# Macaron layer on eight cores: one weight kept in SBUF across all stages, fewer K and V buffers, PSUM casts on one engine

## The chip, the cores and the metric

The kernel runs on the 8 cores of one Trainium2 chip. Each core works on one of 8 batch entries, with no exchange between cores. The metric is the device time in microseconds of the slowest core.

## The reference

For each batch entry x is 4096 tokens by 1024 features, float32; weights are 1024 by 1024.

```python
def _reference_tuple_inner(x, W_r, W_k, W_v, mu_r, mu_k):      # the FFN
    x_prev = jnp.concatenate([jnp.zeros((B, 1, C), x.dtype), x[:, :-1, :]], axis=1)
    xr = mu_r * x + (1.0 - mu_r) * x_prev
    xk = mu_k * x + (1.0 - mu_k) * x_prev
    r = jax.nn.sigmoid(jnp.einsum('btc,dc->btd', xr, W_r))
    k_act = jnp.square(jax.nn.relu(jnp.einsum('btc,dc->btd', xk, W_k)))
    out = r * jnp.einsum('btc,dc->btd', k_act, W_v)
# attention: one head over all 1024 features, causal
    q, k, v = (jnp.einsum('oi,bsi->bso', w, x) for w in (w_q, w_k, w_v))
    scores = jnp.einsum('bqd,bkd->bqk', q, k) / sqrt(1024), masked causally
    ctx = softmax(scores) @ v
    return jnp.einsum('oi,bsi->bso', w_o, ctx)
# the layer
x = x + 0.5 * FFN(layernorm(x)); x = x + ATTN(layernorm(x)); x = x + 0.5 * FFN(layernorm(x))
```

Both FFNs use the same three weights.

## The kernel before

One program per core goes through five stages with a barrier after each. A small planner (class `G`) takes nodes in program order; a node waits for the last writer of what it reads and for the readers and the writer of what it writes, by names such as `MM0` or `WRT`. Each engine runs its nodes strictly in program order, and so do the two queues that issue DMAs, SP ("sync") and POOL ("gpsimd"). SBUF buffers of a stage are released at its end; the results go through DRAM (`S_x1`, `S_q`, `S_K`, `S_V`, `S_ctx`, `S_x2`) in blocks of 512 tokens, of which there are 8.

- Stage 1a, the first FFN: `prep_weight` brings a weight into SBUF transposed, in 8 steps of a load through the two small buffers `wl` (POOL queue), 8 transposes on TensorE into `pt`, and a copy by ScalarE (line 228). f_wr goes to `wrT`, f_wk to `wkT`, f_wv to `wvT`.
- Stage 1b, `p1b_*`: layer norm, transposes, then `p1b_B`: eight projections of 8 matmuls each for q and eight for K, alternating between the two PSUM banks `mm[0]` and `mm[1]`; each result is cast to bf16 into `qb` or `kbb`, by ScalarE for even `oc` and by VectorE for odd. Then four groups of V matmuls. Between K and V come the statistics of the block after next (`p1b_pre`: VectorE line 237 to 248, ScalarE ln and exp, lines 251 and 254). `p1b_post` of the next block follows: normalisation on VectorE, transposes, four copies by ScalarE (line 282).
- The attention stage. `p2_A(b)` computes the scores of query block b against K blocks 0 to b. Each K block is loaded on SP's queue (1 MB) into one of three buffers `Kb` in turn, and takes 4 groups of 8 matmuls (line 685). The softmax's exponentials are `p2_Aexp`. `p2_Bhalf(b, fh)` is probabilities times V for one half of the columns: for fh = 0 the probabilities of each K block are transposed (line 787), copied by ScalarE (line 801) and multiplied (line 813); for fh = 1 only multiplied. V half-blocks (0.5 MB) are loaded on POOL's queue into one of four buffers `Vb` in turn; `p2_prefV(b)` issues the first four of fh = 0 ahead. At the end of each half VectorE scales the four accumulators into `ctxsb` (line 822). The order is A(0), Aexp(0), and then for each b: A(b+1), prefV(b), Bhalf(b, 0), Aexp(b+1), Bhalf(b, 1), store of ctx on POOL's queue.
- Stage 3a, the output projection, and stage 3b, the second FFN, which is built as stage 1a and prepares the three FFN weights anew. Its start, in program order:

```python
    prep_weight("f_wr", wrT3, "WRT3")
    p3b_load(0)
    ...
    p3b_stats(0)
    p3b_nrm(0)
    p3b_fm(0)
    prep_weight("f_wk", wkT3, "WKT3")
```

`p3b_load` issues an x2c load of 2 MB on SP's queue (four buffers, so four loads go out at once); `p3b_fm` ends with a POOL copy into `lastc` (line 973), behind which the f_wk loads stand in POOL's order.

Of the kernel before, what the change touches and what calls it, by code (L numbers as in the profile page):

```python
# [7 lines left out]
BF16 = mybir.dt.bfloat16  # L8
# [130 lines left out]
def build_program(T=4096, debug=()):  # L139
    import contextlib  # L140
    nc = bass.Bass("TRN2", target_bir_lowering=False)
    g = G(nc)

    S1 = 512
# [14 lines left out]
    for nm in ("a_wq", "a_wk", "a_wv", "a_wo", "f_wr", "f_wk", "f_wv"):  # L159
# [23 lines left out]
    mv = [nc.alloc_sbuf_tensor(f"mv{k}", [128, 2 * 4], F32) for k in range(2)]  # L183
    vtmp = nc.alloc_sbuf_tensor("vtmp", [128, 4], F32)
    vtmp2 = nc.alloc_sbuf_tensor("vtmp2", [128, 4], F32)
    rstd = [nc.alloc_sbuf_tensor(f"rstd{k}", [128, 4], F32) for k in range(2)]
    wl = [nc.alloc_sbuf_tensor(f"wl_{k}", [128, 1024], BF16) for k in range(2)]

    mm = [nc.alloc_psum_tensor(f"mm{k}", [128, 512], F32) for k in range(2)]
# [8 lines left out]
          writes=("MURT",), slot=g.slot("murt"))  # L198
    g.dma("sync", muk_tm[:], muk_d.rearrange("(c p) -> c p", p=128),
          writes=("MUKT",), slot=g.slot("mukt"))  # L200
# [217 lines left out]
                       writes=(xbk,))  # L418

    st = contextlib.ExitStack()  # L420
    wrT = st.enter_context(nc.sbuf_tensor("wrT", [128, 8 * 1024], BF16))
    wkT = st.enter_context(nc.sbuf_tensor("wkT", [128, 8 * 1024], BF16))
    wvT = st.enter_context(nc.sbuf_tensor("wvT", [128, 8 * 1024], BF16))
    x01 = [st.enter_context(nc.sbuf_tensor(f"x01_{k}", [128, G1 * 1024], F32))
# [91 lines left out]
    st = contextlib.ExitStack()  # L516
# [35 lines left out]
    def p1b_B(i, mid=None):  # L552
        xf = xn2f[i % 2]
        xfk = f"XN2F{i % 2}"
        for dst, dkey, wT, wkey in ((qb, "QB", wqT, "AWQ"), (kbb, "KB", wkTa, "AWK")):
            for oc in range(8):
                k = cnt2[0] % 2
                cnt2[0] += 1
                proj_node(S1, xf, (xfk,), wT, wkey, oc, k)
                eng = "scalar" if oc % 2 == 0 else "vector"  # L560
                if eng == "scalar":
                    g.node("scalar", lambda e, k=k, oc=oc, dst=dst: e.copy(
                        dst[:, S1 * oc:S1 * oc + S1], mm[k][:, 0:S1]),
                        reads=(f"MM{k}",), writes=(dkey,))
                else:
                    g.node("vector", lambda e, k=k, oc=oc, dst=dst: e.tensor_copy(  # L566
                        dst[:, S1 * oc:S1 * oc + S1], mm[k][:, 0:S1]),
                        reads=(f"MM{k}",), writes=(dkey,))
        if mid is not None:
            mid()  # L570
        vb3 = vbb.ap().rearrange("p (gr d) -> p gr d", d=1024)
        for gq in range(G1):
            sl = gq % 3
            if sl < 2:
                def pvf(e, gq=gq, sl=sl, xf=xf):
                    last = None
                    for h in range(2):
                        for ic in range(8):
                            last = e.matmul(  # L579
                                big[sl][:, 512 * h:512 * h + 512],  # L580
                                xf[:, S1 * ic + 128 * gq:S1 * ic + 128 * gq + 128],
                                wvTa[:, 1024 * ic + 512 * h:1024 * ic + 512 * h + 512],
                                start=(ic == 0), stop=(ic == 7))
                    return last
                g.node("tensor", pvf, reads=(xfk, "AWV"), writes=(f"BIG{sl}",))
                g.node("scalar", lambda e, gq=gq, sl=sl, vb3=vb3: e.copy(
                    vb3[:, gq, :], big[sl][:]),
                    reads=(f"BIG{sl}",), writes=("VB",))
            else:
                def pvf2(e, gq=gq, xf=xf):  # L590
                    last = None
                    for h in range(2):
                        for ic in range(8):
                            last = e.matmul(
                                mm[h][:, 0:512],
                                xf[:, S1 * ic + 128 * gq:S1 * ic + 128 * gq + 128],
                                wvTa[:, 1024 * ic + 512 * h:1024 * ic + 512 * h + 512],
                                start=(ic == 0), stop=(ic == 7))
                    return last
                g.node("tensor", pvf2, reads=(xfk, "AWV"),  # L600
                       writes=("MM0", "MM1"))
                def cpv2(e, gq=gq, vb3=vb3):
                    e.copy(vb3[:, gq, 0:512], mm[0][:, 0:512])
                    return e.copy(vb3[:, gq, 512:1024], mm[1][:, 0:512])
                g.node("scalar", cpv2, reads=("MM0", "MM1"), writes=("VB",))
        qb3 = qb.ap().rearrange("p (c s) -> p c s", s=S1)
        kb3 = kbb.ap().rearrange("p (c s) -> p c s", s=S1)
        g.dma("gpsimd", sq_t[:, :, S1 * i:S1 * i + S1], qb3, reads=("QB",),
              writes=("RG_q",), slot=g.slot("qbst"))
        g.dma("gpsimd", sk_t[:, :, S1 * i:S1 * i + S1], kb3, reads=("KB",),  # L610
              writes=("RG_K",), slot=g.slot("kbst"))
        g.dma("gpsimd", sv_t[i], vb3, reads=("VB",), writes=("RG_V",),
              slot=g.slot("vbst"))
# [8 lines left out]
    for i in range(NT1):  # L622
        mid = (lambda i2=i + 2: p1b_pre(i2)) if i + 2 < NT1 else None
        p1b_B(i, mid=mid)
        if i + 1 < NT1:
# [6 lines left out]
    qblk = [st.enter_context(nc.sbuf_tensor(f"qblk_{k}", [128, 8 * 512], BF16))  # L632
            for k in range(2)]
    Kb = [st.enter_context(nc.sbuf_tensor(f"Kb_{k}", [128, 8 * 512], BF16))
          for k in range(3)]
    Vb = [st.enter_context(nc.sbuf_tensor(f"Vb_{k}", [128, 4 * 512], BF16))
          for k in range(4)]
    srow = [st.enter_context(nc.sbuf_tensor(f"srow_{s}", [128, T], F32))
            for s in range(4)]
    prow = [st.enter_context(nc.sbuf_tensor(f"prow_{s}", [128, T], BF16))  # L640
# [25 lines left out]
    def p2_A(b):  # L666
# [3 lines left out]
              sq_t[:, :, QB * b:QB * b + QB], reads=("RG_q",), writes=(qk,),  # L670
              slot=g.slot(qk))
        for kbi in range(b + 1):
            kkey = f"KB_{kbi % 3}"
            g.dma("sync", Kb[kbi % 3].ap().rearrange("p (c s) -> p c s", s=512),
                  sk_t[:, :, 512 * kbi:512 * kbi + 512], reads=("RG_K",),
                  writes=(kkey,), slot=g.slot(kkey))
            for s in range(4):
# [3 lines left out]
                def sf(e, k=k, s=s, kbi=kbi, par=par, N=N):  # L681
                    last = None
                    qh = qblk[par]
                    for ic in range(8):
                        last = e.matmul(  # L685
                            mm[k][:, 0:N],
                            qh[:, 512 * ic + 128 * s:512 * ic + 128 * s + 128],
                            Kb[kbi % 3][:, 512 * ic:512 * ic + N],
                            start=(ic == 0), stop=(ic == 7))
                    return last  # L690
                g.node("tensor", sf, reads=(qk, kkey), writes=(f"MM{k}",))
# [57 lines left out]
                reads=(f"LSM{par}",), writes=(f"LIV{par}",))  # L749

    def p2_prefV(b):
        for kbi in range(min(4, b + 1)):
            vkey = f"VB_{kbi % 4}"
            g.dma("gpsimd",
                  Vb[kbi % 4].ap().rearrange("p (gr d) -> p gr d", d=512),
                  sv_t[kbi][:, :, 0:512], reads=("RG_V",), writes=(vkey,),
                  slot=g.slot(vkey))

# [5 lines left out]
    def p2_Bhalf(b, fh):  # L764
# [1 line left out]
        n = 512 * (b + 1)  # L766
        nh = (n // 1024) * 512 if n >= 1024 else n
        for kbi in range(b + 1):
            vkey = f"VB_{kbi % 4}"
            if fh == 1 or kbi >= min(4, b + 1):  # L770
                g.dma("gpsimd",
                      Vb[kbi % 4].ap().rearrange("p (gr d) -> p gr d", d=512),
                      sv_t[kbi][:, :, 512 * fh:512 * fh + 512],
                      reads=("RG_V",), writes=(vkey,), slot=g.slot(vkey))
            half = 0 if 512 * (kbi + 1) <= nh else 1
# [30 lines left out]
                           writes=(ptk[2 * sp], ptk[2 * sp + 1]))  # L806
            def avf(e, kbi=kbi, b=b):
                last = None
                vb3 = Vb[kbi % 4].ap().rearrange("p (gr d) -> p gr d", d=512)
                for s in range(4):  # L810
                    jmax = s if kbi == b else 3
                    for j in range(jmax + 1):
                        last = e.matmul(  # L813
                            acc_ap(s),
                            pTs4[s][kbi][:, 128 * j:128 * j + 128],
                            vb3[:, j, :],
                            start=(kbi == 0 and j == 0),
                            stop=(kbi == b and j == jmax))
                return last
# [105 lines left out]
    st.close()  # L925

    st = contextlib.ExitStack()
    wrT3 = st.enter_context(nc.sbuf_tensor("wrT3", [128, 8 * 1024], BF16))
    wkT3 = st.enter_context(nc.sbuf_tensor("wkT3", [128, 8 * 1024], BF16))
    wvT3 = st.enter_context(nc.sbuf_tensor("wvT3", [128, 8 * 1024], BF16))  # L930
    x2c = [st.enter_context(nc.sbuf_tensor(f"x2c_{k}", [128, G1 * 1024], F32))
# [46 lines left out]
    def p3b_B1(i):  # L978
        def mid(i=i):
            if i + 2 < NT1:  # L980
                p3b_stats(i + 2)
            if i + 1 < NT1:
                p3b_fm(i + 1)
        xbk = f"X2C_{i % 4}"
        x3 = x2c[i % 4].ap().rearrange("p (gr d) -> p gr d", d=1024)
        ffn_mm(S1, xrc[i % 2], f"XRc{i % 2}", xkc[i % 2], f"XKc{i % 2}",
               relu3, "RL3_", rc, "RBc", x3, xbk,
               wrT3, "WRT3", wkT3, "WKT3", wvT3, "WVT3", cnt3, mid=mid)

    def p3b_B2(i):  # L990
        xbk = f"X2C_{i % 4}"
# [1 line left out]
        g.dma("gpsimd", out_t1[i], x3, reads=(xbk,), writes=("RG_OUT",),  # L993
              slot=g.slot(f"outst_{i % 4}"))

    prep_weight("f_wr", wrT3, "WRT3")
    p3b_load(0)
    if NT1 > 1:
        p3b_load(1)
# [56 lines left out]
```

How the kernel before makes its waits and increments, by code:

```python
                def body(eng):  # L120
                    wm = {}
                    for n in per[ename]:
                        for dd in n.deps:
                            h, v = nodes[dd].milestone
                            k = id(h)
                            if wm.get(k, 0) < v:
                                eng.wait_ge(h, v)
                                wm[k] = v
                        instr = n.fn(eng)
                        if n.slot is not None:
                            instr.then_inc(n.slot.h, 16)
                        elif n.milestone is not None:
                            instr.then_inc(n.milestone[0], 1)
```

## Time and profile before

| | |
|---|---|
| median of 3 runs | 2443.75 us (2441.52 to 2444.79) |
| the profiled execution | 2441.1 us |
| its span, slowest core (core 3) | 2439.6 us |
| spans of the eight cores | 2425.3 to 2439.6 us |
| TensorE matmuls busy | 1839.4 us (75%) |
| VectorE, ScalarE, POOL busy | 40%, 26%, 15% |
| mean granted TensorE clock, core 3 | 0.905 of full |

The profile is of one execution, on its slowest core. Times in it are microseconds from the first instruction of the span. PE is TensorE (PEld its weight loads), DVE VectorE, ACT ScalarE, POOL GpSimd, SP the queue of SyncE. "L685" is line 685 of the kernel before. In brackets behind a row stands how long the engine was idle before it and what ended the wait. By the chain the stages lie at about: 1a to 540, 1b to 1035, attention to 1710, 3a to 1895, 3b to the end.

### The profile page before, as it was taken

Reading aid. Unit: us, or ns where it says so; the run is one execution under the profiler, and the core shown is the slowest. Engines: PE = TensorE matmul, PEld = TensorE weight load, DVE = VectorE, ACT = ScalarE, POOL = GpSimd, SP = SyncE. Lnnn points to the kernel's source line nnn. Section 1 sums busy time; section 2 is a strip of 40 time slices with the busy share of each in tenths; the row PEclk is TensorE's granted clock in tenths of the full one; section 3 lists DMA queues with packets and bytes.
Section 4 is the critical chain, followed back from the end, with each engine's and each line's share of the span. In section 5 each row is a group of like instructions: output and inputs, shape, how many; then the busy total and the mean of one; then the engine's idle time right before and its main releaser. Section 6 shows DMA issues by size and latency. Waiting matters only on the chain.

```text
span 2439.6 us, 29026 instructions; the slowest of 8 cores (2425.3 to 2439.6 us)
## 1 busy us (share of the span) xinstructions
PE 1839.4 (75%) x9522; PEld 886.2 (36%) x9522; DVE 978.0 (40%) x1372; ACT 630.0 (26%) x890; POOL 355.6 (15%) x375
## 2 busy tenths in 40 slices
PE   2588888862798999758878879766598157888886
PEld 1333333322344444324334334333343133333332
DVE  2367776612132222046434425100022236777761
ACT  2332222213222222211232240420321233232221
POOL 1123322211000000000010100011000112332221
PEclk9999999985799999879999999999699569999998
DMA  6422120127333211165535535132785641111011
GB/s 177 66 69 70 69 70 35 46 86 174 63 113 125 87 70 70 69 195 177 179 110 161 176 112 153 61 113 84 210 310 190 189 69 70 69 70 70 35 44 60
DMA packets 110609, 266.23 MB, mean 109 GB/s; under 512 B 4848, under 2 KB 50048, under 8 KB 110464
## 3 DMA queue, kind: packets, MB, share of 16 engines
q0 software_dynamic: 43264, 142.62, 19.9%
q1 hardware_dynamic: 67200, 121.75, 15.5%
q8 instruction: 82, 1.34, 0.2%
q14 instruction: 63, 0.52, 0.1%
HBM read 201.43 MB, written 83.89 MB: 117 GB/s over the span
## 4 chain that ended last, share of the span: by engine, by line
PE 70%; DMA 12%; ACT 8%; issue 5%; DVE 4%; POOL 1%; ACTq 0%; POOLq 0%; DVEq 0%; SPq 0%; PEldq 0%
PE mm L309 20%; PE big L813 11%; PE mm L685 9%; PE big L326 7%; PE big L376 7%; PE big L882 3%; PE big L579 3%; DMA wl<-f_wr 3%; ACT pTs L801 3%; PE mm L395 2%; PE mm L341 2%; PE pt L222 2%; DVE ctxsb L822 2%; ACT xnf L282 2%; DMA wl<-f_wk 1%
## 5 line engine op out<-in xcount | busy, mean ns | idle before, releaser
L813 PE MATMUL big<-Vb,pTs 128*128 128x512 bf16 x1056 | 257.1, 399 | 112.4 <-ACT pTs L801 59.9
L222 PE MATMUL pt<-idb_sb,wl 128*128 128x128 bf16 x640 | 81.0, 307 | 249.5 <-DMA wl<-f_wr 73.7
L685 PE MATMUL mm<-Kb,qblk 128*128 128x512 bf16 (+3 forms) x1152 | 238.9, 369 | 34.9 <-DMA Kb<-S_K 26.7
L376 PE MATMUL big<-wvT,relu 128*128 128x512 bf16 x768 | 170.9, 379 | 36.1 <-POOL relu L365 36.1
L813 PEld LDWEIGHTS big<-Vb,pTs 128*128 128x128 bf16 x1056 | 102.2, 101 | 255.4 <-issue 157.4
L365 POOL TENSOR_TENSOR relu<-relu 128x512 bf16<-128x512 bf16 x128 | 161.7, 1265 | 84.2 <-ACT relu L362 83.2
L685 PEld LDWEIGHTS mm<-Kb,qblk 128*128 128x128 bf16 x1152 | 111.7, 100 | 161.5 <-issue 54.7
L822 DVE TENSOR_SCALAR ctxsb<-big,liv 128x512 bf16<-128x512 f32 x64 | 48.1, 751 | 299.3 <-PE big L813 294.1
L222 PEld LDWEIGHTS pt<-idb_sb,wl 128*128 128x128 bf16 x640 | 62.0, 138 | 269.0 <-issue 268.9
L309 PE MATMUL mm<-xn2f,wqT 128*128 128x512 bf16 x512 | 129.5, 420 | 11.9 <-ACT xn2f L282 11.9
L376 PEld LDWEIGHTS big<-wvT,relu 128*128 128x128 bf16 x768 | 74.0, 98 | 130.4 <-issue 43.6
L85 POOL DMA_DIRECT2D Vb<-S_V x72 | 53.8, 749 | 462.5 <-PE pt L787 335.3
L309 PE MATMUL mm<-xkb,wkT 128*128 128x512 bf16 x512 | 120.7, 400 | 0.0
L801 ACT COPY pTs<-pt 128x512 bf16<-128x512 bf16 (+2 forms) x144 | 68.8, 565 | 197.2 <-PE pt L787 197.2
L309 PE MATMUL mm<-xkc,wkT 128*128 128x512 bf16 x512 | 118.4, 394 | 0.0
L566 DVE CAST qb<-mm 128x512 bf16<-128x512 f32 x32 | 22.1, 691 | 235.6 <-PE mm L309 235.6
L362 ACT ACTIVATE relu<-mm 128x512 bf16<-128x512 f32 x128 | 76.4, 597 | 150.3 <-PE mm L309 150.3
L309 PE MATMUL mm<-xn2f,wkTa 128*128 128x512 bf16 x512 | 111.8, 379 | 0.0
L326 PE MATMUL big<-wrT,xrc 128*128 128x512 bf16 x384 | 90.9, 396 | 19.7 <-DVE x2c L387 19.7
L709 DVE TENSOR_REDUCE cmx<-srow 128x1 f32<-128x512 f32 (+2 forms) x144 | 92.3, 641 | 31.2 <-ACT srow L693 18.3
L326 PE MATMUL big<-wrT,xrb 128*128 128x512 bf16 x384 | 89.1, 390 | 19.7 <-DVE x L387 19.7
L698 DVE TENSOR_SCALAR srow<-mm 128x512 f32<-128x512 f32 (+3 forms) x114 | 74.8, 657 | 62.2 <-PE mm L685 62.2
(127 smaller groups left out, 2393.2 us busy)
## 6 DMA issues: line engine op xcount, KB each, us to landing
Kb<-S_K SPq DMA_DIRECT2D x36, 1024.0 KB, 8.1
Vb<-S_V POOLq DMA_DIRECT2D x72, 512.0 KB, 4.7
x<-x SPq DMA_DIRECT2D x8, 2048.0 KB, 12.4
S_x<-x POOLq DMA_DIRECT2D x8, 2048.0 KB, 8.3
x1t<-S_x SPq DMA_DIRECT2D x8, 2048.0 KB, 10.4
x1c<-S_x SPq DMA_DIRECT2D x8, 2048.0 KB, 10.0
S_x<-x1c POOLq DMA_DIRECT2D x8, 2048.0 KB, 8.4
x2c<-S_x SPq DMA_DIRECT2D x8, 2048.0 KB, 10.5
```

The lines of the kernel that those rows point to most:

```text
L222: last = e.transpose(pt[ptk][:, 128 * ic:128 * ic + 128], wli[:, 128 * ic:128 * ic + 128], idb[:])
L309: last = e.matmul(mm[mmk][:, 0:S], wT[:, 1024 * ic + 128 * oc:1024 * ic + 128 * oc + 128], rhs[:, S * ic:S * ic + S], start=(ic == 0), sto ...
L326: last = e.matmul(big[sl][:, 512 * h:512 * h + 512], xr[:, S * ic + 128 * m:S * ic + 128 * m + 128], wrT[:, 1024 * ic + 512 * h:1024 * ic ...
L362: g.node("scalar", lambda e, k=k, oc=oc: e.activation(relu_b[:, S * oc:S * oc + S], mm[k][:, 0:S], AF.Relu), reads=(f"MM{k}",), writes=(rl ...
L365: g.node("gpsimd", lambda e, oc=oc: e.tensor_mul(relu_b[:, S * oc:S * oc + S], relu_b[:, S * oc:S * oc + S], relu_b[:, S * oc:S * oc + S]) ...
L376: last = e.matmul(big[sl][:, 512 * h:512 * h + 512], relu_b[:, S * ic + 128 * m:S * ic + 128 * m + 128], wvT[:, 1024 * ic + 512 * h:1024 * ...
L685: last = e.matmul(mm[k][:, 0:N], qh[:, 512 * ic + 128 * s:512 * ic + 128 * s + 128], Kb[kbi % 3][:, 512 * ic:512 * ic + N], start=(ic == 0 ...
L698: g.node("vector", lambda e, k=k, s=s, kbi=kbi, N=N: e.tensor_scalar_mul(srow[s][:, 512 * kbi:512 * kbi + N], mm[k][:, 0:N], 0.03125), rea ...
L709: g.node("vector", lambda e, s=s, kbi=kbi, par=par, N=N: e.reduce_max(cmx[par][:, 8 * s + kbi:8 * s + kbi + 1], srow[s][:, 512 * kbi:512 * ...
L801: last = e.copy(pTs4[s][kbi][:, 0:128 * (jmax + 1)], pt[a][:, 512 * si:512 * si + 128 * (jmax + 1)])
L813: last = e.matmul(acc_ap(s), pTs4[s][kbi][:, 128 * j:128 * j + 128], vb3[:, j, :], start=(kbi == 0 and j == 0), stop=(kbi == b and j == jmax))
L822: g.node("vector", lambda e, s=s, fh=fh, par=par: e.tensor_scalar(ctxsb[:, 1024 * s + 512 * fh:1024 * s + 512 * fh + 512], acc_ap(s), liv[ ...
```

## The change

`wrT` is allocated for the whole program instead of for stage 1a, and stage 3b uses it; the second preparation of f_wr (8 loads, 64 transposes, 8 copies) is gone. To make room for its 16 KB per partition in the attention stage, K has two buffers instead of three (one is 8 KB per partition) and V three instead of four (4 KB); prefetching of V goes three deep. In stage 1b all sixteen casts of a block are on ScalarE.

```diff
+    wrT = nc.alloc_sbuf_tensor("wrT", [128, 8 * 1024], BF16)
...
-    wrT = st.enter_context(nc.sbuf_tensor("wrT", [128, 8 * 1024], BF16))
...
-                eng = "scalar" if oc % 2 == 0 else "vector"
-                if eng == "scalar":
-                    g.node("scalar", lambda e, k=k, oc=oc, dst=dst: e.copy(
-                        dst[:, S1 * oc:S1 * oc + S1], mm[k][:, 0:S1]),
-                        reads=(f"MM{k}",), writes=(dkey,))
-                else:
-                    g.node("vector", lambda e, k=k, oc=oc, dst=dst: e.tensor_copy(
-                        dst[:, S1 * oc:S1 * oc + S1], mm[k][:, 0:S1]),
-                        reads=(f"MM{k}",), writes=(dkey,))
+                g.node("scalar", lambda e, k=k, oc=oc, dst=dst: e.copy(
+                    dst[:, S1 * oc:S1 * oc + S1], mm[k][:, 0:S1]),
+                    reads=(f"MM{k}",), writes=(dkey,))
...
     Kb = [st.enter_context(nc.sbuf_tensor(f"Kb_{k}", [128, 8 * 512], BF16))
+          for k in range(2)]
+    Vb = [st.enter_context(nc.sbuf_tensor(f"Vb_{k}", [128, 4 * 512], BF16))
           for k in range(3)]
-    Vb = [st.enter_context(nc.sbuf_tensor(f"Vb_{k}", [128, 4 * 512], BF16))
-          for k in range(4)]
...
-            kkey = f"KB_{kbi % 3}"
+            kkey = f"KB_{kbi % 2}"
...
-        for kbi in range(min(4, b + 1)):
-            vkey = f"VB_{kbi % 4}"
+        for kbi in range(min(3, b + 1)):
+            vkey = f"VB_{kbi % 3}"
...
-            vkey = f"VB_{kbi % 4}"
-            if fh == 1 or kbi >= min(4, b + 1):
+            vkey = f"VB_{kbi % 3}"
+            if fh == 1 or kbi >= min(3, b + 1):
...
-    wrT3 = st.enter_context(nc.sbuf_tensor("wrT3", [128, 8 * 1024], BF16))
...
-               wrT3, "WRT3", wkT3, "WKT3", wvT3, "WVT3", cnt3, mid=mid)
+               wrT, "WRT", wkT3, "WKT3", wvT3, "WVT3", cnt3, mid=mid)
...
-    prep_weight("f_wr", wrT3, "WRT3")
```

## Rows read from the trace of the kernel before

**Rows 1.** The page: its head, and the shares of the chain

```profile
span 2439.6 us, 29026 instructions; the slowest of 8 cores (2425.3 to 2439.6 us)
...
PE 70%; DMA 12%; ACT 8%; issue 5%; DVE 4%; POOL 1%; ACTq 0%; POOLq 0%; DVEq 0%; SPq 0%; PEldq 0%
```

**Rows 2.** The chain in time order, last stage's start: start, length, what

```profile
1896.38 12.36 DMA wl<-f_wr
...
1931.66 4.49 DMA wl<-f_wr
...
1996.98 8.23 PE big L326 x32
```

**Rows 3.** The timeline there; then DMA issues: count, KB each, us to landing

```profile
1895.32 8.51 SPq L85 DMA_DIRECT2D x2c<-S_x  x4
...
1908.18 4.84 DVE L237 BATCH_NORM_STATS2 bn<-x2c 128x6 f32<-128x512 f32 x8 [21.95 <-DMA wl<-f_wr]
...
1913.65 0.17 DVE L248 TENSOR_SCALAR vtmp<-mv 128x4 f32<-128x4 f32 x1
...
1938.30 0.21 ACT L251 ACTIVATE vtmp<-vtmp 128x4 f32<-128x4 f32 x1
...
1947.77 2.32 POOL L973 COPY lastc<-xnf 128x8 bf16<-128x8 bf16 x1 [15.43 <-ACT xnf L282]
1950.04 1.05 POOL L85 DMA_DIRECT2D wl<-f_wk  x2
...
x2c<-S_x SPq DMA_DIRECT2D x1, 2048.0 KB, 12.8
...
x2c<-S_x SPq DMA_DIRECT2D x4, 2048.0 KB, 8.2
...
x1t<-S_x SPq DMA_DIRECT2D x1, 2048.0 KB, 11.3
```

**Rows 4.** The timeline of stage 1b: two casts and the hand-over

```profile
764.45 0.58 ACT L562 CAST kbb<-mm 128x512 bf16<-128x512 f32 x1 [2.87 <-PE mm L309]
...
766.19 0.69 DVE L566 CAST kbb<-mm 128x512 bf16<-128x512 f32 x1 [2.76 <-PE mm L309]
...
779.99 1.01 ACT L586 CAST vbb<-big 128x1024 bf16<-128x1024 f32 x1 [2.38 <-PE big L579]
780.90 4.48 ACT L282 COPY xn2f<-pt 128x1024 bf16<-128x1024 bf16 x4
```

**Rows 5.** SP's timeline: K loads issued in A(3), and two in A(7)

```profile
1141.49 0.36 SPq L85 DMA_DIRECT2D Kb<-S_K  x1
...
1486.78 0.36 SPq L85 DMA_DIRECT2D Kb<-S_K  x1
...
1493.71 0.36 SPq L85 DMA_DIRECT2D Kb<-S_K  x1
```

**Rows 6.** POOL's timeline: V loads issued in A(3) and in A(7)

```profile
1138.34 2.23 POOL L85 DMA_DIRECT2D Vb<-S_V  x3
...
1483.63 2.97 POOL L85 DMA_DIRECT2D Vb<-S_V  x4
```

**Rows 7.** One K load: issued at 1099.65, 1141.49, 1486.78, 1389.10; us to landing

```profile
Kb<-S_K SPq DMA_DIRECT2D x1, 1024.0 KB, 8.2
...
Kb<-S_K SPq DMA_DIRECT2D x1, 1024.0 KB, 11.3
...
Kb<-S_K SPq DMA_DIRECT2D x1, 1024.0 KB, 13.1
...
Kb<-S_K SPq DMA_DIRECT2D x1, 1024.0 KB, 7.1
```

**Rows 8.** PE's timeline behind gaps; then windows: busy by engine, granted clock, DMA

```profile
1346.63 5.76 PE L813 MATMUL big<-Vb,pTs 128*128 128x512 bf16 x16 [4.61 <-DMA Vb<-S_V]
1352.64 3.61 PE L813 MATMUL big<-Vb,pTs 128*128 128x512 bf16 x16 [0.26 <-PE big L813]
...
1454.32 6.52 PE L813 MATMUL big<-Vb,pTs 128*128 128x512 bf16 x16 [3.69 <-DVE ctxsb L822]
...
1668.69 5.16 PE L813 MATMUL big<-Vb,pTs 128*128 128x512 bf16 x16 [3.69 <-DVE ctxsb L822]
...
1370.00:1376.00 6.00, 5.27 (x26) 2.44 (x26) 5.29 (x9) 0.00 (x0) 3.72 (x5) 1.00 0.69 189
...
1453.00:1461.00 8.00, 6.52 (x16) 2.21 (x16) 0.96 (x2) 7.63 (x11) 0.39 (x1) 0.57 0.53 189
```

More of the change, by code:

```diff
@@ L672, in p2_A @@
         for kbi in range(b + 1):
-            kkey = f"KB_{kbi % 3}"
-            g.dma("sync", Kb[kbi % 3].ap().rearrange("p (c s) -> p c s", s=512),
+            kkey = f"KB_{kbi % 2}"
+            g.dma("sync", Kb[kbi % 2].ap().rearrange("p (c s) -> p c s", s=512),
                   sk_t[:, :, 512 * kbi:512 * kbi + 512], reads=("RG_K",),
@@ L687, in sf @@
                             qh[:, 512 * ic + 128 * s:512 * ic + 128 * s + 128],
-                            Kb[kbi % 3][:, 512 * ic:512 * ic + N],
+                            Kb[kbi % 2][:, 512 * ic:512 * ic + N],
                             start=(ic == 0), stop=(ic == 7))
@@ L751, in p2_prefV @@
     def p2_prefV(b):
-        for kbi in range(min(4, b + 1)):
-            vkey = f"VB_{kbi % 4}"
+        for kbi in range(min(3, b + 1)):
+            vkey = f"VB_{kbi % 3}"
             g.dma("gpsimd",
-                  Vb[kbi % 4].ap().rearrange("p (gr d) -> p gr d", d=512),
+                  Vb[kbi % 3].ap().rearrange("p (gr d) -> p gr d", d=512),
                   sv_t[kbi][:, :, 0:512], reads=("RG_V",), writes=(vkey,),
@@ L768, in p2_Bhalf @@
         for kbi in range(b + 1):
-            vkey = f"VB_{kbi % 4}"
-            if fh == 1 or kbi >= min(4, b + 1):
+            vkey = f"VB_{kbi % 3}"
+            if fh == 1 or kbi >= min(3, b + 1):
                 g.dma("gpsimd",
-                      Vb[kbi % 4].ap().rearrange("p (gr d) -> p gr d", d=512),
+                      Vb[kbi % 3].ap().rearrange("p (gr d) -> p gr d", d=512),
                       sv_t[kbi][:, :, 512 * fh:512 * fh + 512],
@@ L808, in avf @@
                 last = None
-                vb3 = Vb[kbi % 4].ap().rearrange("p (gr d) -> p gr d", d=512)
+                vb3 = Vb[kbi % 3].ap().rearrange("p (gr d) -> p gr d", d=512)
                 for s in range(4):
```

## Prediction

> **What bounds the kernel now.** I read the page first. The chain that ended last is 70% TensorE and 12% DMA over a span of 2439.6 us [rows 1]: the program is a train of matmuls, and it can gain only where TensorE stands still and lose only where it is made to. So I looked for TensorE's waits next to each edit, in the chain in order of time, the timeline, and the times from a load's issue to its landing. Three places matter.
>
> At the start of the last stage the chain runs through loads of f_wr, their transposes and their copies for 42 us before the layer norm of the first block can go on [rows 2]. In phase 1b (the projections of q, K and V) TensorE waits for ScalarE only where one block hands over to the next [rows 4]. In the attention stage the score matmuls never wait for a K load inside a phase, but they are close to it: the loads are issued just as a buffer comes free and take 7 to 13 us, against 7 us of matmuls per K block [rows 5, 7].
>
> **Part 1: wrT is kept, and its second preparation goes.** Removed: 8 loads, 64 transposes, 8 copies. What they cost is read from what they hold up. The chain has f_wr from the barrier on, and ScalarE takes up the layer norm's ln (line 251) at 1938.30, right behind the last wrT copy, although VectorE had its input ready at 1913.65 + 0.17 = 1913.82 [rows 2, 3]. After the change ScalarE has nothing ahead of it, and the wait becomes the one for x2c. That load is issued at 1895.32 and lands 12.8 us later now, among the f_wr loads [rows 3]. In mid-stage such a load, issued alone, takes 8.2 us, and the first x1t load, with two others behind it and weight loads from some 4 us on, takes 11.3 [rows 3]. It will still have three others behind it, so I take 10, between those two: landed at 1905.3, VectorE from 1905.4, 5.6 us of statistics (1908.18 to 1913.82), ln at about 1911.1. That is 27.2 us earlier. The f_wk loads follow lastc's copy (POOL, 1947.77, then 1950.04) and move with it to about 1923, when the fourth x2c load may be just landing; I take 0.2 us off. Everything from ln to the first main matmul at 1996.98 keeps its length, since it is bound by the f_wk and f_wv loads, which follow lastc. **Part 1: -27.0 us.** Bounds: -29 (x2c in 8.2) and -22 (x2c still 12.8, which leaves 24.4, and 2.4 lost by f_wk loads behind x2c). What is late next is f_wk, as before.
>
> **Part 2: 64 casts move from VectorE to ScalarE.** Per block of 512 tokens, 8 casts. A projection's eight matmuls take 1.73 us (the starts of two neighbouring casts, 764.45 and 766.19, are that far apart), a ScalarE cast takes 0.58 and a VectorE cast 0.69 [rows 4]. With all on ScalarE it works 0.58 in every 1.73, and each mm bank is free about 0.85 us after its matmuls end (0.26 to start, 0.58 to run), while TensorE comes back to it after 1.73. The matmuls are the cover; without it, 64 x 0.58 = 37 us would be on the path. Behind the casts on ScalarE stand ln and exp of the block after next, the V copies and the xn2f copies. The hand-over wait comes from the last V copy (779.99) and the four xn2f copies (780.90 to 785.4), which start with the last V matmuls, 14 us after the last cast, so they don't move [rows 4]. VectorE is free earlier, but its layer norm work feeds transposes that stand behind the V matmuls in TensorE's order. **Part 2: 0 us**, bounds -1 and +4 (0.5 at each of 8 blocks).
>
> **Part 3: K from three buffers to two, V from four to three.** Now, when phase A(b) (the scores of query block b) starts, blocks 0, 1 and 2 are loaded, and the load for block 3 is issued when block 0 is done. With two buffers that first load is for block 2. Same moment, same neighbours in the queues, but needed one block sooner: at the end of block 1. The moment is a bad one. POOL has just issued the store of ctx and three or four V loads [rows 6].
>
> First loads: there are six such phases, A(2) to A(7). The load issued at the end of block 0 took 8.2, 11.3, 13.3, 12.7, 12.3 and 13.1 us; three of these are shown [rows 7]. Mean 11.8. Block 1 takes about 7.1 us: the issues at the ends of blocks 0 and 1 are 6.9 apart in A(7) [rows 5] and 6.9 to 7.3 in the others. With 0.2 us for issue and start, the stall is 6 x (11.8 + 0.2 - 7.1) = 29.4 us. Against it: from A(4) on one V load fewer is ahead. From the first V issue to the K landing it is 1141.49 + 11.3 - 1138.34 = 14.5 us with three V loads and 1486.78 + 13.1 - 1483.63 = 16.3 with four [rows 5 to 7]; the four phases with four give 16.0 in the mean. So 1.5 us less in four phases, -6.0. **Stalls: +23.4.** Bounds 22 (relief of 1.8) and 29.4 (no relief).
>
> The clock: a stall of 4 to 5 us is followed by slow matmuls. Seven gaps of 3.69 to 4.61 us stand in the attention stage; the sixteen matmuls after them take 5.16 to 6.52 us, mean 5.65, where others take 3.61, and the granted clock is 0.57 in such a stretch and 1.00 in an ordinary one [rows 8]. None of these gaps interrupts a dense phase like A, so this is a carry-over. I take 2.0 us for each of five stalls (A(2)'s is 1.3): **+10.2.** Bounds 0 and 5 x 2.9 = 14.5. The Trainium skill's page "TensorE: Matmul & The Clock Gate", section "HAM oscillation — how this bites in real kernels", says just that: matmul bursts parted by waits for a DMA restart cold each time. By it the total holds this term; without it the total is the first rival below.
>
> Later loads: two blocks are now ahead, and a quiet load takes 7.1 [rows 7] against 6.9 per block; every second one is late by 7.1 + 0.2 - 6.9 = 0.4, four times in all: **+1.6.** The short last block's load takes 5.3 and is hidden.
>
> V: in the first half of phase B (probabilities times V, left half of the columns) a V block lasts 6.3 us and in the second 3.9, and a load in the second half, issued three blocks ahead, has two blocks to land in, 7.7 us against 3.9. Only the hand-over to the second half is tight, where the new first load must wait for the very last block. That happens when the number of blocks is one more than a multiple of the number of buffers: now at 5 blocks, where the gap is 4.61 instead of 3.69 [rows 8], then at 4 and 7. One more such place: **+0.9.** Bounds 0 and 2.8 (all three).
>
> **Sum.** 23.4 + 10.2 + 1.6 + 0.9 = +36.1 for part 3, -27.0 for part 1, 0 for part 2: +9.1 us. The profiled execution took 2441.1 us (span 2439.6 and 1.5 around it), so 2450.2; the median of the runs shown is 2443.75, 2.65 above that execution, which makes 2453. The sum's own bounds are -29 + 22 - 1 = -8 and -22 + 29.4 + 14.5 + 1.6 + 2.8 + 4 = +30.
>
> **Rivals.** (a) *The stalls come, the clock holds.* All of part 3 but the 10.2: net -1, 2443. For it: A is dense before and after a stall, the seven gaps lie in a stage that also has 1.3 us gaps. Against: all seven showed it, at lengths no greater than those forecast.
>
> (b) *Two K buffers are nearly enough* (the other side). If the first loads land in 9 us, because the queues are emptier, stalls are 6 x 2.1 = 12.6, too short for the clock, and the sum is 12.6 + 2.5 - 27 = -12: 2432. It decides from a mean first load of about 10.2 us down, where part 3 costs 22 and the total falls 0.2% under the old time. Against: the V loads and the ctx store that fill the queues are still issued there.
>
> (c) *The start of the last stage does not shrink.* The x2c loads, 8.4 MB, could be the bound, with f_wk queued behind them; first x2c at 13 and f_wk 8 us late would leave a gain of 15: 2465. Against: the f_wk loads go out some 27 us after the x2c loads, and K loads of 1 MB queued behind one another land 3 us apart.
>
> (d) *ScalarE holds up the projections*: a wait of 0.5 us in each of the 64 pairs would be +32, 2485. The Trainium skill's page "TensorEngine Tiling (Array Packing)", section "PSUM Bottleneck", asks to use both ScalarE and VectorE for emptying PSUM; by it this edit is a loss. The rows give a third of ScalarE's time in use, so it has little chance here.
>
> **Chances.** Forecast 0.58, (a) 0.17, (b) 0.13, (c) 0.08, (d) 0.04. Range 2436 to 2466: it takes in the forecast's bounds but the last few us, (a), (c) and the near half of (b). A change of 0.2%, 4.9 us, is about what a measurement of this kernel can tell from none. Slower by more: 0.53 of the forecast's share (its low end lies within 0.2%), (c) and (d): 0.65. Within: 0.05 + 0.15 = 0.20. Faster: (b) and a little of (a): 0.15.
>
> **What would show it.** After the change: x2c's first load in about 10 us and ln about 16 us after the stage's barrier instead of 43; no wait of TensorE in phase 1b beyond the present ones; in each of A(3) to A(7) one wait of "PE mm L685" for "DMA Kb", 3.5 to 5 us, before block 2, and 1 to 2 us in A(2); granted clock 0.5 behind each of the long ones. The prediction is wrong if those waits are under 3 us, if the clock stays at 1.00 behind them, or if the last stage's start keeps its length.

## The result and the profile after

The changed kernel takes 2449.27 us (median of 34 runs) against 2443.1 us for the kernel before (34 runs); the ratio is 1.0026, with a 95% interval of 1.0019 to 1.0033. It is slower by 6 us. Forecast were +9 us and the interval 2436 to 2466.

The page of the profile after (its slowest core is core 1): the head, the chain's shares, the score matmuls, and the casts' engine.

```profile
span 2444.8 us, 28922 instructions; the slowest of 8 cores (2424.1 to 2444.8 us)
...
PE 68%; DMA 14%; ACT 7%; issue 5%; DVE 4%; POOL 1%; ACTq 0%; POOLq 0%; DVEq 0%; SPq 0%; PEldq 0%
...
L679 PE MATMUL mm<-Kb,qblk 128*128 128x512 bf16 (+3 forms) x1152 | 246.6, 376 | 58.1 <-DMA Kb<-S_K 51.5
```

Against [rows 1], the DMA's share of the chain has grown from 12% to 14%. The score matmuls now idle 51.5 us for K loads. (In the kernel before, on core 3, it was 26.7, all of it at the very start of the stage, where the pipeline fills. On core 1 after, 26.0 of the 51.5 come later, from A(2) on.)

A total of +6 us says little about parts that pull in opposite directions, so I cut every core's span at the same events: the first x1t load, the first projection, the first qblk load, the first ctxt load, the first x2c load, the first matmul on xrc. Medians over the eight cores, in us, worked out from the two traces:

| stretch | before | after | forecast | measured |
|---|---|---|---|---|
| stage 1a | 539.9 | 540.0 | 0 | +0.1 |
| 1b, start (until the first projection) | 94.7 | 99.4 | 0 | +4.7 |
| 1b, main part | 396.6 | 396.2 | 0 | -0.4 |
| attention | 670.8 | 698.7 | +36.1 | +27.9 |
| stage 3a | 185.5 | 184.4 | 0 | -1.1 |
| last stage, start | 101.4 | 73.4 | -27.0 | -28.0 |
| last stage, main part | 442.6 | 442.5 | 0 | -0.1 |

The measured column adds up to +3.1. The time moved by more, +6.2, because it is that of the slowest core, which is core 3 before and core 1 after.

On the chips of the experiments one stage or another of some cores ran at a lower granted clock in most executions, the kernel before included, so that totals there have wide intervals, and the experiments are read by these stretches.

The rows below are of core 3, which is also the core shown of the kernel before. First the timeline of the last stage's start:

```profile
1922.08 5.55 SPq L85 DMA_DIRECT2D x2c<-S_x  x4
...
1931.99 4.84 DVE L238 BATCH_NORM_STATS2 bn<-x2c 128x6 f32<-128x512 f32 x8 [19.14 <-DMA x2c<-S_x]
...
1937.74 0.20 ACT L252 ACTIVATE vtmp<-vtmp 128x4 f32<-128x4 f32 x1 [53.92 <-DVE vtmp L249]
...
1996.80 3.62 PE L327 MATMUL big<-wrT,xrc 128*128 128x512 bf16 x8
```

and the row of its first x2c load among the DMA issues (count, KB, us to landing):

```profile
x2c<-S_x SPq DMA_DIRECT2D x1, 2048.0 KB, 9.8
```

From the first x2c issue to ln it is 15.7 us, where [rows 3] have 43.0. The load lands in 9.8, and ln follows the statistics directly.

The waits of TensorE in the attention stage from 1090 us on (total, times, longest):

```profile
PE mm L679 <- DMA Kb<-S_K: 22.8, 7, 5.6
```

and its timeline where it waits before K block 2 of A(3) to A(7):

```profile
1152.23 2.10 PE L679 MATMUL mm<-Kb,qblk 128*128 128x512 bf16 x9 [3.65 <-DMA Kb<-S_K]
...
1215.17 2.12 PE L679 MATMUL mm<-Kb,qblk 128*128 128x512 bf16 x5 [3.84 <-DMA Kb<-S_K]
...
1297.29 2.29 PE L679 MATMUL mm<-Kb,qblk 128*128 128x512 bf16 x5 [3.50 <-DMA Kb<-S_K]
...
1398.70 1.87 PE L679 MATMUL mm<-Kb,qblk 128*128 128x512 bf16 x4 [5.58 <-DMA Kb<-S_K]
...
1515.24 2.26 PE L679 MATMUL mm<-Kb,qblk 128*128 128x512 bf16 x6 [3.23 <-DMA Kb<-S_K]
```

These are the forecast stalls. The one of A(2), forecast with 1.3 us, is this:

```profile
1105.64 1.65 PE L679 MATMUL mm<-Kb,qblk 128*128 128x128 bf16 x13 [2.06 <-DMA Kb<-S_K]
```

Windows of 9 or 10 us from the five later places; the third number from the end is the mean granted clock:

```profile
1152.00:1161.00 9.00, 8.27 (x47) 4.30 (x48) 5.62 (x9) 0.28 (x1) 0.00 (x0) 1.00 0.60 202
1215.00:1224.00 9.00, 8.83 (x34) 3.71 (x35) 4.13 (x6) 0.00 (x0) 0.00 (x0) 0.81 0.22 74
1398.00:1408.00 10.00, 9.30 (x34) 3.81 (x35) 4.13 (x6) 0.00 (x0) 0.00 (x0) 0.74 0.17 54
1515.00:1524.00 9.00, 8.76 (x33) 3.69 (x34) 4.13 (x6) 0.00 (x0) 0.00 (x0) 0.81 0.24 79
1297.00:1306.00 9.00, 8.71 (x33) 3.67 (x34) 4.13 (x6) 0.00 (x0) 0.00 (x0) 0.81 0.23 74
```

Four of these five stalls are followed by a stretch at the lower level (1.2 of 2.4 GHz); the one of 3.65 us is not. A mean of 0.81 over 9 us is here 3.4 us at half clock and the rest at full clock, which loses 9 x 0.19 = 1.7 us. Behind the longest stall TensorE worked 4.4 us at half clock and lost 2.2 (0.7 us of that window lies before its matmuls start). The stall of 2.06 us in A(2) was followed by 3.4 us at half clock too (1106.15 to 1109.56): 1.7. Together 4 x 1.7 + 2.2 = 9.0 us.

Core 3 is typical. Over the eight cores there are 48 stalls before block 2, and 42 of them are followed by the lower level. Medians per core: 22.6 us of waits for K from A(2) on, 9.2 us lost to the clock behind them.

Last, what was not forecast: the timeline of stage 1b's start.

```profile
613.10 2.99 DVE L263 TENSOR_SCALAR xn2b<-x1t,mv,rstd 128x1024 bf16<-128x1024 f32 x4 [0.21 <-ACT rstd L255]
...
616.17 0.36 SPq L85 DMA_DIRECT2D x1t<-S_x  x1
...
628.86 1.01 PE L223 MATMUL pt<-idb_sb,wl 128*128 128x128 bf16 x8 [7.52 <-DMA wl<-a_wv]
```

VectorE normalises block 1 at 613, before the projections of block 0 have begun. In the kernel before that came after them, at 673.54, because VectorE's casts of block 0 stood ahead of it in program order. Its end frees an x1t buffer, SP sends the next 2 MB load at once, and TensorE waits 7.5 us for a piece of a_wv that now shares the DMA engines with it. Before, the fifth x1t load went out at 676.60, with no weight load around. All of TensorE's waits for a_wv add up to 12.5 to 16.0 us per core before (median 13.5) and 19.0 to 20.7 after (19.4). The stretch as a whole scatters more: on core 3 itself it grew by only 0.5 (97.3 to 97.8), because core 3 had the longest one before.

### The profile page after: what moved, and what is told of

The parts are those of the page before. It is cut to its first block, busy times and chain, and to the rows that moved or that the text cites. A ratio compares the mean times of both kernels' runs of the same rounds, so it can differ in the third digit from the quotient of the medians.

```text
span 2444.8 us, 28922 instructions; the slowest of 8 cores (2424.1 to 2444.8 us)
## 1 busy us (share of the span) xinstructions
PE 1837.7 (75%) x9458; PEld 880.0 (36%) x9458; DVE 934.1 (38%) x1308; ACT 659.4 (27%) x946; POOL 351.1 (14%) x367
## 3 DMA queue, kind: packets, MB, share of 16 engines
q0 software_dynamic: 42112, 140.52, 19.4%
## 4 chain that ended last, share of the span: by engine, by line
PE 68%; DMA 14%; ACT 7%; issue 5%; DVE 4%; POOL 1%; ACTq 0%; POOLq 0%; DVEq 0%; SPq 0%; PEldq 0%
PE mm L310 20%; PE big L807 11%; PE big L327 7%; PE big L377 7%; PE mm L679 7%; DMA Kb<-S_K 4%; PE big L876 3%; PE big L573 3%; ACT pTs L795 3%; PE mm L396 2%; PE mm L342 2%; PE pt L223 2%; DMA wl<-f_wk 2%; ACT xnf L283 2%; DMA wl<-f_wr 1%
## 5 line engine op out<-in xcount | busy, mean ns | idle before, releaser
L679 PE MATMUL mm<-Kb,qblk 128*128 128x512 bf16 (+3 forms) x1152 | 246.6, 376 | 58.1 <-DMA Kb<-S_K 51.5
L223 PE MATMUL pt<-idb_sb,wl 128*128 128x128 bf16 x576 | 72.8, 306 | 208.6 <-DMA wl<-a_wq 43.9
L223 PEld LDWEIGHTS pt<-idb_sb,wl 128*128 128x128 bf16 x576 | 55.7, 137 | 226.0 <-issue 225.9
L278 PE MATMUL pt<-idb_sb,xn_tm 128*128 128x128 bf16 x512 | 42.6, 240 | 83.6 <-ACT xnf L283 49.0
```

The source lines that it names most:

```text
L223: last = e.transpose(pt[ptk][:, 128 * ic:128 * ic + 128], wli[:, 128 * ic:128 * ic + 128], idb[:])
L679: last = e.matmul(mm[k][:, 0:N], qh[:, 512 * ic + 128 * s:512 * ic + 128 * s + 128], Kb[kbi % 2][:, 512 * ic:512 * ic + N], start=(ic == 0 ...
```

## The experiments

I read the edits by stage. "1b start", "attention" and "last start" are the medians over the eight cores of the stretches in the table above.

| kernel | 1b start | attention | last start | ratio of totals, 95% interval |
|---|---|---|---|---|
| before | 94.7 | 670.8 | 101.4 | |
| after | 99.4 | 698.7 | 73.4 | 1.0026 (1.0019 to 1.0033) |
| only the buffers | 92.7 | 695.5 | 98.8 | 1.0122 (1.0089 to 1.0154) |
| only K's buffers | 94.6 | 704.3 | 98.1 | 1.0163 (1.0134 to 1.0192) |
| only the casts | 99.8 | 667.2 | 100.2 | 1.0030 (0.9991 to 1.0070) |
| casts, x1t load held | 93.3 | 668.1 | 99.4 | 0.9952 (0.9890 to 1.0014) |
| after, casts split | 94.5 | 695.5 | 73.8 | 0.9951 (0.9895 to 1.0007) |
| after, V chained | 99.6 | 672.8 | 73.3 | 0.9966 (0.9875 to 1.0057) |
| after, V chained, casts split | 92.5 | 672.2 | 73.1 | 0.9934 (0.9861 to 1.0007) |
| weights through DRAM | 93.0 | 669.5 | 32.6 | 0.9760 (0.9679 to 0.9841) |
| the same, second run | 93.5 | 669.8 | 32.8 | 0.9848 (0.9700 to 0.9997) |
| after, again | 100.6 | 695.8 | 74.2 | none |

**1. Only the buffers.** The kernel before, with

```diff
-          for k in range(3)]        # Kb
+          for k in range(2)]
-          for k in range(4)]        # Vb
+          for k in range(3)]
```

and the indices that go with them.

> The kernel before with only the buffers cut: two for K, three for V; f_wr is still prepared twice and the casts are still split. Theory: this alone costs what the attention stage lost, 28 us of stage time in the median core (22.5 of it waits of the score matmuls for K, the rest the clock and the V hand-overs), so 2443 + 28 = 2471, ratio 1.0115. Rival (two K buffers are nearly enough, and the attention stage lost its time to something that came with the kept weight, such as where the tiles lie in SBUF): under 2455, ratio below 1.005.

The attention stage takes 695.5 us with these edits and 667.2 in "only the casts", which was run beside it and leaves that stage alone: +28.3. The whole loss of the attention stage comes from the buffers, and the rival falls; the ratio expected, 1.0115, lies in the measured interval. TensorE's waits for K on core 6, total, times, longest:

```profile
PE mm L685 <- DMA Kb<-S_K: 19.3, 8, 3.7
```

**2. Only K's buffers.** As 1, with V left at four.

> The kernel before with only K cut to two buffers; V keeps four. Theory: the first K load of a phase has four V loads ahead instead of three, which the prediction prices at 1.5 us in each of four phases, and no V hand-over is added (0.9 forecast, 2.9 read from the trace after): 28 + 6 - 3 = 31 us, 2474. Rival 1 (one V load more or less ahead changes nothing): 25 us, 2468. Rival 2 (the V buffers cost more than the K buffers): under 2457.

This is worse than cutting both: 704.3, which is 37 above the neighbour run that leaves the stage alone and 8.8 above run 1. The waits for K grow; core 2:

```profile
PE mm L685 <- DMA Kb<-S_K: 30.1, 8, 5.7
```

Over eight cores, the waits of the score matmuls for K from A(2) on have the median 28.0 here and 21.7 in run 1. One V load fewer ahead of four K loads is thus worth 6.3 us of waits, where the prediction had 6.0, and the clock's recovery after longer waits adds to it: behind the stalls it costs 12.3 us here and 9.1 in run 1 (medians). The smaller V ring was, by itself, a gain as long as K had two buffers. Rivals 1 and 2 fall; my own 31 us was too low as well. The clock's 3.2 us is half of what it misses; the rest is open.

**3. Only the casts.**

```diff
-                eng = "scalar" if oc % 2 == 0 else "vector"
-                if eng == "scalar":
...
+                g.node("scalar", lambda e, k=k, oc=oc, dst=dst: e.copy(
```

> The kernel before with only the casts changed: all 64 odd ones on ScalarE. Theory, formed on the trace after: ScalarE has room, but VectorE is free to run ahead, frees an x1t buffer early, and the 2 MB load that this lets go lands among the a_wv loads; the start of stage 1b is 4 to 5 us longer and nothing else changes: 2447.5, ratio 1.0018. Rival 1 (the prediction's: no effect): 2443, ratio 1.000. Rival 2 (ScalarE holds up the projections): the main part of stage 1b is longer by 5 us or more.

The start of stage 1b is 99.8 and its main part 396.0, as before: ScalarE holds nothing up. The waits for a_wv are 19.9 in the median, as after. The total's interval includes both no change and the 1.0018 expected. Timeline of core 4: the fifth x1t load, and TensorE's wait for a_wv.

```profile
616.24 0.36 SPq L85 DMA_DIRECT2D x1t<-S_x  x1
...
626.63 1.01 PE L222 MATMUL pt<-idb_sb,wl 128*128 128x128 bf16 x8 [5.91 <-DMA wl<-a_wv]
```

**4. The casts, with that load held back.** As 3, and

```diff
-        g.dma("sync", x3, sx1_t[i], reads=("RG_X1",), writes=(xbk,),
+        g.dma("sync", x3, sx1_t[i],
+              reads=("RG_X1", "AWV") if i == 4 else ("RG_X1",),
+              writes=(xbk,), slot=g.slot(xbk))
```

> The kernel before with all casts on ScalarE, and the load of the fifth x1t block held back until a_wv is prepared. Theory (the loss in stage 1b is the early x1t load among the a_wv loads): the start of stage 1b is back at 94 to 95 us and the time at 2443, ratio 1.000, although all casts are on ScalarE. Rival (ScalarE's casts are themselves the loss, or something else of the cast change): the start stays at about 99 and the time at 2447.5.

On core 4 the load now goes out behind a_wv:

```profile
632.26 0.36 SPq L85 DMA_DIRECT2D x1t<-S_x  x1
```

and the start of stage 1b takes 93.3, with every cast on ScalarE; the waits for a_wv are back at 13.5 in the median. The early load is the whole loss of this part; the casts themselves cost nothing.

**5. The changed kernel, casts split again** (the edit of 3 undone).

> The changed kernel with the casts split over ScalarE and VectorE again. Theory: the start of stage 1b is 4 to 5 us shorter than in the changed kernel, all else equal: 2444.5, ratio to the kernel before 1.0006; minus the run with only the buffers cut, it gives the kept weight alone: -28 us. Rival (casts have no effect): 2449, ratio 1.0026.

The ratio's interval holds the 1.0006 expected and not the rival's 1.0026. By stages it is 94.5 in the start of stage 1b, and 73.8 in the last stage's start against 98.8 in run 1: the kept weight alone gives 25.0 in this pair, a little less than the 28.0 between the two first profiles.

**6. V prefetch chained.** The changed kernel, with

```diff
-            g.dma("sync", Kb[kbi % 2]...
+            kload[b, kbi] = g.dma("sync", Kb[kbi % 2]...
...
+        ahead = kload.get((b + 1, 2))
         for kbi in range(min(3, b + 1)):
-            g.dma("gpsimd",
+            ahead = g.dma("gpsimd",
...
-                  slot=g.slot(vkey))
+                  slot=g.slot(vkey), deps=() if ahead is None else (ahead,))
```

> The changed kernel with the V prefetch of a phase chained: its first load waits until the K load for block 2 has landed, each further one until the one before has landed. Theory (the first K load is late because it shares the DMA engines with the V loads): K lands in 6 to 8 us instead of 10 to 12, the stalls before block 2 fall from 3.2 to 4.7 us to under 1.5 each, too short to lower the clock, and the attention stage gets back 20 of its 28 us: 2429, ratio 0.994. Rival 1 (the store of ctx and the neighbouring cores make the load slow, not V): stalls of 3 us stay, 2446 to 2450. Rival 2: the stalls move to block 3, whose load now meets the V loads: 2440 or more, with waits before block 3 in the trace.

The attention stage is back at 672.8, from 698.7, with two K and three V buffers. (The runs beside it that leave this stage alone, 4 and 8, have 668.1 and 669.5, so 3 to 5 us of the loss are left.) Of core 3, the first V load of A(6) on POOL's timeline:

```profile
1385.98 0.75 POOL L85 DMA_DIRECT2D Vb<-S_V  x1 [10.26 <-PE mm L680]
```

the K load for block 2 of that phase (KB, us to landing):

```profile
Kb<-S_K SPq DMA_DIRECT2D x1, 1024.0 KB, 6.6
```

and the waits for K in the stage (median of the eight cores 4.9, against 22.6 in the changed kernel):

```profile
PE mm L680 <- DMA Kb<-S_K: 7.1, 7, 1.9
```

The same load took 12.3 us in the changed kernel, behind a burst of three V loads. It is no single case: the loads for block 2 in A(3) to A(7) landed in 9.7 to 12.3 us on the eight cores of the changed kernel and in 5.2 to 7.6 here. (The row names a matmul as what ended POOL's wait; the K load landed at 1378.85 + 6.6 = 1385.4, half a microsecond before the V load went out.) Rival 1 falls, since the store of ctx is still where it was; rival 2 shows as waits of at most 1.9 us on this core and 2.3 on any. So the loss of part 3 was not the price of two buffers but of two buffers and a burst of V loads at the one moment when K is urgent. The total shows no difference from the kernel before (0.9875 to 1.0057); the cores' spans in this profile are 2403.2 to 2422.8, those of the changed kernel 2424.1 to 2444.8.

**7. Both mended.** Run 6 with the casts split.

> The changed kernel with both losses mended: the V prefetch chained behind the K load for block 2, and the casts split over both engines again. Theory: the kept weight's 28 us in full, less 2 for what is left of the stalls, and no loss in stage 1b: 2443 - 26 = 2417, ratio 0.9894; stage times 94 (start of 1b), 672 (attention), 73 (start of the last stage). Rival (a part of the gain was the state of the chip in the earlier runs): 2425 or more, ratio above 0.993.

The stage times are those expected: 92.5, 672.2, 73.1. The sum of the three is 29 us below that of the kernel before. The total's ratio, 0.9934 with an interval to 1.0007, doesn't show a gain beyond its own uncertainty: it holds the 0.9894 expected and the rival's values from 0.993 up as well. So the gain stands on the stage times alone.

**8. The weights through DRAM.** The kernel before, all buffers as they were:

```diff
+        if 1 <= i <= 3:
+            g.dma("gpsimd", S_w[i - 1], (wrT, wkT, wvT)[i - 1][:],
+                  reads=(("WRT", "WKT", "WVT")[i - 1],), writes=(f"DW{i - 1}",),
+                  slot=g.slot(f"dw{i - 1}"))
...
-    prep_weight("f_wr", wrT3, "WRT3")
     p3b_load(0)
-    if NT1 > 1:
-        p3b_load(1)
+    wload(0, wrT3, "WRT3")
+    p3b_load(1)
+    wload(1, wkT3, "WKT3")
+    wload(2, wvT3, "WVT3")
...
-    prep_weight("f_wk", wkT3, "WKT3")
...
-    prep_weight("f_wv", wvT3, "WVT3")
```

> The kernel before (three K and four V buffers, casts split), with the three transposed FFN weights stored to DRAM during stage 1a (2 MB each, bf16) and loaded in the last stage instead of being prepared again. Same result, no preparation in the last stage, and no SBUF held through the attention stage. Theory: the last stage's start shrinks from 101 us to the layer norm chain, some 36 us (10 for x2c, 6 statistics, 3 normalisation, 6 transposes, 8 mixing), the stores are hidden in stage 1a, whose DMA engines are at a tenth: 2443 - 65 = 2378, ratio 0.973. Rival (the 6 MB of weights and 8 MB of x2c, at some 300 GB/s, hold the first matmuls to 50 us): 2392, ratio 0.979.

> The kernel before with the transposed FFN weights stored to DRAM in stage 1a and loaded in the last stage, once more beside the others on one chip, since its time so far has an interval of 1.6%. Theory: the start of the last stage 33 us instead of 101, its main part 2 to 3 us longer: 2443 - 66 = 2377, ratio 0.973. Rival: as the earlier median, 0.976 or above.

It is faster than the kernel before in both runs: 0.976 and 0.985, intervals 0.968 to 0.984 and 0.970 to 0.9997. How much faster the totals don't settle; the second median lies on the side of the rival of that run. The last stage's start takes 32.6 us instead of 101.4; its main part is 2.7 longer, and stage 1a with the three stores is at 540.0 as before. That makes 66 us, or 0.973, which lies in both intervals. The timeline of core 4:

```profile
1886.82 0.36 SPq L85 DMA_DIRECT2D x2c<-S_x  x1
...
1901.53 0.20 ACT L253 ACTIVATE vtmp<-vtmp 128x4 f32<-128x4 f32 x1 [52.14 <-DVE vtmp L250]
...
1919.30 6.02 PE L328 MATMUL big<-wrT,xrc 128*128 128x512 bf16 x20 [9.60 <-DVE xrc L298]
```

The first matmul now waits for VectorE's mixing, not for a weight: the start is the layer norm chain and no more. The rival (transfers bound it at 50 us) falls.

**9. The changed kernel again**, beside 7 and the second run of 8.

> The changed kernel itself, beside the two others on the same chip: ratio 1.0026, as on record, with 99 us in the start of stage 1b, 698 in the attention stage and 73 in the start of the last stage.

100.6, 695.8 and 74.2: the stage times repeat within 3 us. No ratio of totals could be formed.

## Why the prediction was right, and where its terms were off

*Part 1, -27.0.* Measured -28.0 in the medians, -26.8 on core 3. The step that took x2c's landing between two rows (8.2 and 11.3, taken 10) met 9.8, and the chain from ln to the first matmul kept its length: 59.1 us against 58.7. Runs 5 and 8 show the same mechanism from other sides.

*Part 2, 0.* The step "VectorE is free earlier, but its layer norm work feeds transposes that stand behind the V matmuls" failed. It asked who waits for VectorE's results and not what VectorE's progress releases. It releases an x1t buffer, and with it a 2 MB load into the middle of the a_wv preparation: +4.7. Run 3 has it alone, run 4 takes the load out of the way and the loss is gone. The prediction's sign "no wait of TensorE in phase 1b beyond the present ones" was missed with it. The first half of the step, that ScalarE has room for 64 more casts, held: 396.2 in the main part against 396.6. The Trainium skill's page "TensorEngine Tiling (Array Packing)", section "PSUM Bottleneck", gives its advice to use both engines for matmuls that were sped up by packing, which is not the case here; taken as a general rule, as the prediction took it for rival (d), it would have had the loss in the projections, and no run here shows one there.

*Part 3, +36.1.* The mechanism was right and run 1 gives it whole, +28.3. In the two first profiles it is +31.2 by the medians of die 1's cores and +23.1 by those of die 0, where the clock had short stretches at 0.81 before (see the last section). By terms, on core 3:

- Stalls before block 2 and later: forecast 23.4 + 1.6 = 25.0, measured 22.8 (21.9 before block 2 and 0.9 later). The relief by one V load fewer, 6.0, is measured at 6.3 (runs 1 and 2).
- The clock: forecast 10.2 for five long stalls, measured 9.0, of which 7.3 behind four of the five and 1.7 behind A(2)'s, to which the prediction gave nothing. The long ones were 3.2 to 5.6 us long; the carry-over from the gaps of phase B [rows 8] was sound but not certain in each case, and a wait of 2.06 us was enough once, so "too short for the clock" in rival (b), said of waits of 2.1 us, did not hold. The Trainium skill's page "TensorE: Matmul & The Clock Gate", section "HAM oscillation — how this bites in real kernels", said that bursts parted by DMA waits restart cold; the trace agrees for five of the six stalls on this core and for 42 of 48 on all. With the stalls gone (run 6), the stage is within 2.0 us of the first profile of the kernel before, and 3 to 5 us above the runs beside it.
- V: forecast +0.9. The gaps above 2.5 us before V matmuls, from 1097 us on, sum to 40.9 against 37.3: +3.6. The new one at b = 6 is 6.26, not 4.61, and the start of B(7) has 11.45 instead of 10.52:

```profile
1605.12 4.97 PE L807 MATMUL big<-Vb,pTs 128*128 128x512 bf16 x16 [6.26 <-DMA Vb<-S_V]
...
1644.38 5.81 PE L807 MATMUL big<-Vb,pTs 128*128 128x512 bf16 x16 [11.45 <-DMA Vb<-S_V]
```

- Not in the sum: the second half of B(0) waits 4.68 us for its V load instead of 8.05, since one K load fewer is preloaded beside it: -3.4.

```profile
1084.45 1.01 PE L807 MATMUL big<-Vb,pTs 128*128 128x512 bf16 x2 [4.68 <-DMA Vb<-S_V]
```

These make 22.8 + 9.0 + 3.6 - 3.4 = 32.0; the stage grew by 26.4 on this core (674.7 to 701.1). The clock's records have the rest: the stretches at 0.81 told of below cost 3.7 before and 0.8 after (-2.9), and those at half clock behind the gaps of phase B cost 15.9 before and 13.3 after (-2.6). Everything else nets to under 1 us.

So the sum, +9.1, came near +6.2 partly by luck, because two errors cancelled: part 3 was 8 too dear and part 2 was 4.7 too cheap. Rival (a), that the clock holds, is refuted for four of the five stalls it speaks of; (b), that first loads land in 9 us, by 8.8 to 12.3 us on core 3, though their mean, 10.3, is only just above the 10.2 from which it would have decided; (c) by the last stage's start; (d) by stage 1b's main part.

## What to carry to other kernels

When work is moved off an engine, ask which buffers that engine's progress frees and which transfer this lets go, not only who waits for its results. When a ring of buffers is cut, find the load that goes out at the worst moment: whether the cut costs 28 us or some 2 to 5 depended on the order of two queues, not on the number of buffers. And a result that is needed again much later can go through DRAM: three loads of 2 MB replaced 66 us of loads, transposes and copies, and needed no SBUF in between.

## What the runs showed of the hardware

On core 3 a K load of 1 MB took 5.3 us at the least in the kernel before. In A(6) it took 6.6 behind the store of ctx alone (run 6) and 12.3 with three V loads of 0.5 MB ahead of it on another queue (the changed kernel). Over all cores and A(3) to A(7) it is 5.2 to 7.6 against 9.7 to 12.3: a load on one queue is not protected from those on another.

Besides the two levels there are short stretches at a granted share of 0.81 in the kernel before, on the four cores of die 0 only, early in the dense phases A(3) to A(6) (on two of them in A(2) and A(7) too). A window of core 3, of which 4.65 us are at 0.81 and the rest at 1.00:

```profile
1379.00:1385.00 6.00, 6.00 (x26) 2.54 (x25) 4.19 (x7) 0.00 (x0) 0.00 (x0) 0.85 1.03 319
```

By the clock's records they cost that core 3.7 us in the attention stage before and 0.8 after. The Trainium skill's page "TensorE: Matmul & The Clock Gate", section "Seeing it yourself", describes a limit at 13/16 of the clock when three cores of a die run dense matmuls; the share agrees. The rest agrees less: all eight cores were dense here, yet die 1 has none of it and on die 0 a stretch lasts 4.5 to 6.2 us. One could think that the new stalls made it rarer, but the attention stage of runs 3, 4 and 8, which has no such stalls, shows none of it on any core. In several experiments it appears instead in other stages, on cores 0 and 1, 2 and 3, 4 and 5 or 6 and 7 together, for some 135 us or more in all. No run here tests what sets it off.
